# Contexts of 16-wide attention heads turned in 32x32 blocks on VectorE instead of on TensorE, in a chain of three attention layers

## What was changed

The two banks of `probs_v` are now read by VectorE, which turns them in 32x32 blocks on the way to `ot_raw` (`v.transpose`, 128 x 512 float32 each). One reciprocal takes all sums, two multiplications write the divided heads to `ctx_q` in another order of columns, and one more block transpose of 128 x 512, from SBUF to SBUF, gives `ctx_t` (`heads_back`). The units `heads_q` and `heads_t` of TensorE are gone, and so are ScalarE's `probs_v` and `heads_t`. The rows of the five output weights are put in the order that the blocks leave. Of the first loads, ScalarE issues the first column vectors and `own_qkv`; SyncE issues the others as units of its list, most of them behind the first load of x, and the 13 late ones (`loads.rest`) one by one between elements 4 and 7. The lists of all engines have new places and a new order, `START` is new, and `SPREAD` (shifts of single elements) keeps one entry; the unit that makes the masks keeps its place.

```diff
-START = {"l0": 0.0, "l1": 31.8284, "l2": 64.9766}
+START = {"l0": 0.0, "l1": 31.9, "l2": 64.4657}
 SPREAD = {
-    "l0": {1: (0.0007, 1.0001), 3: (-0.0041, 1.0), -4: (-0.0012, 1.0), -2: (0.0, 0.9969)},
...
+    "l0": {-2: (0.0, 0.9969)},
+    "l1": {},
+    "l2": {},
 }
...
+            if kind == "loads":
+                if key == "first":
+                    for dst, src in passes[0]["v_loads"]:
+                        sp.dma_start(dst, src).then_inc(v_loaded, 16)
...
+                    for n in ("other_o", "ff1", "ff2"):
+                        for dst, src in passes[0]["weights"][n][1]:
+                            sp.dma_start(dst, src).then_inc(arrived[n], 16)
+                    for dst, src in mask_loads:
+                        sp.dma_start(dst, src).then_inc(masks_loaded, 16)
+                else:
+                    dst, src = rest_loads[j]
+                    sp.dma_start(dst, src).then_inc(rest_loaded, 16)
...
# ScalarE
-            elif kind == "probs_v":
...
-                copy(ot_raw[key][:, 2 * j:2 * j + 2, :], halves(bank_of(u, ("probs_v", key, 2 * j))[:, :])).then_inc(a_done.sem, 1)
-            elif kind == "heads_t":
...
-                copy(ctx_t[key][:, :, :], halves(bank_of(u)[:, :])).then_inc(a_done.sem, 1)
...
# VectorE
+            elif kind == "probs_v":
...
+                v.transpose(ot_raw[key][:, 2 * j:2 * j + 2, :].rearrange("p g x -> p (g x)"), bank_of(u, ("probs_v", key, 2 * j))[:, :]).then_inc(
+                    d_done.sem, 1)
             elif kind == "heads_rec":
...
-                by_head = bank_of(u, ("heads_q", key, j))[:, :].rearrange("p (h x) -> p h x", h=H)
-                v.reciprocal(rec[key][:, j, :], by_head[:, :, D]).then_inc(recip_ready.sem, 1)
-            elif kind == "heads_q":
...
-                v.tensor_tensor(ctx_q[key][:, j, :].rearrange("p (h d) -> p h d", d=D), by_head[:, :, 0:D],
-                                rec[key][:, j, :, None].broadcast_to((P, H, D)), ALU.mult).then_inc(d_done.sem, 1)
+                v.reciprocal(rec[key][:, :], ot_raw[key][:, :, :].rearrange("p g (b x) -> p (g b) x", x=32)[:, :, D]).then_inc(recip_ready.sem, 1)
+            elif kind == "heads_mul":
...
+                for n in range(2):
+                    ins = v.tensor_tensor(dst[:, n], src[:, n, :, :, 0:D], by[:, n, :, :, None].broadcast_to((P, 2, T // 32, D)), ALU.mult)
+                ins.then_inc(divided.sem, 1)
+            elif kind == "heads_back":
...
+                v.transpose(ctx_t[key][:, :, :].rearrange("p f t -> p (f t)"), ctx_q[key][:, :, :].rearrange("p t c -> p (t c)")).then_inc(
+                    context_ready.sem, 1)
...
# TensorE
-            elif kind == "heads_q":
...
-                for n in range(G):
-                    ins = nc.tensor.transpose(bank[:, n * P:(n + 1) * P], ot_raw[key][:, n, j * P:(j + 1) * P], ident[:, :])
-                ins.then_inc(d_full.sem, 1)
             elif kind == "project_out":
                 arrive(key + "_o")
-                if w.new(a_done, ("heads_t", key, 0)):
-                    pe.wait_ge(a_done.sem, w.value(a_done, ("heads_t", key, 0)))
+                if w.new(context_ready, ("heads_back", key, 0)):
+                    pe.wait_ge(context_ready.sem, w.value(context_ready, ("heads_back", key, 0)))
...
# preparation of the inputs
+    for name in ("L0_xattn_W_aproj", "L0_xattn_Wcproj", "L1_xattn_o_w", "L1_xattn_co_w", "L2_xattn_wo"):
+        a = _np.asarray(inputs[name])
+        inputs[name] = a.reshape(2, 2, HG, D, C).transpose(0, 2, 1, 3, 4).reshape(C, C)
```

More of the change, by code:

```diff
@@ L46 @@
 PASSES = ("l0", "l1", "l2")
-START = {"l0": 0.0, "l1": 31.8284, "l2": 64.9766}
+START = {"l0": 0.0, "l1": 31.9, "l2": 64.4657}
 SPREAD = {
[3 rows of a table removed]
+    "l0": {-2: (0.0, 0.9969)},
+    "l1": {},
+    "l2": {},
 }
-ONCE = ("masks", "weights")
+ONCE = ("masks", "weights", "loads")
 LISTS = {
@@ new lines @@
+            scores_exp.own.9/1.3553 scores_exp.own.12/1.3590 scores_exp.own.8/1.3628 scores_exp.own.10/1.3665
+            probs_v.own.1/1.3724 scores_exp.own.13/1.3893 probs_v.own.2/1.4370 probs_v.own.3/1.4519 project_out.own.0/1.5767
+            context.c.0/1.6209 norm.1.0/1.7289 project_k.other.0/1.7822 project_q.other.0/1.8025 scores_max.other.6/2.2281
+            scores_max.other.7/2.2330 scores_max.other.2/2.2379 scores_max.other.5/2.2428 scores_max.other.1/2.2733
+            scores_max.other.4/2.2856 scores_max.other.0/2.2973 scores_max.other.3/2.3240 negate_t.other.0/2.4322
@@ new lines @@
+            project_v.other.0/2.4688 scores_exp.other.4/2.5275 scores_exp.other.1/2.5717 scores_exp.other.5/2.6159
+            scores_exp.other.7/2.6256 scores_exp.other.6/2.6306 scores_exp.other.3/2.6748 scores_exp.other.2/2.6797
+            scores_exp.other.0/2.6847 probs_v.other.0/2.7409 probs_v.other.2/2.7507 probs_v.other.3/2.7605
+            probs_v.other.1/2.7703 project_out.other.0/2.8809 norm.2.0/3.0906 ff_in.ff.1/3.1471 ff_in.ff.0/3.1889
+            ff_in.ff.3/3.5325 ff_in.ff.2/3.6897 ff_out.ff.0/3.8417 ff_out.ff.1/3.9201 ff_out.ff.2/4.0240 ff_out.ff.3/4.1079
@@ L84 @@
[L84 to L88, removed]
+            norm.0.0/0.3390 project_q.own.0/0.5228 project_k.own.0/0.5390 scores_exp.own.0/1.2719 scores_exp.own.3/1.2803
@@ new lines @@
+            scores_exp.own.2/1.2887 scores_exp.own.1/1.2971 scores_exp.own.4/1.3055 scores_exp.own.7/1.3139
+            scores_exp.own.6/1.3223 scores_exp.own.5/1.3307 scores_exp.own.11/1.3594 scores_exp.own.9/1.3678
+            scores_exp.own.8/1.3762 scores_exp.own.10/1.3846 scores_exp.own.15/1.3932 scores_exp.own.13/1.4016
+            scores_exp.own.14/1.4100 scores_exp.own.12/1.4184 context.c.0/1.7245 norm.1.0/1.7733 project_k.other.0/1.8428
+            project_q.other.0/1.8546 scores_exp.other.4/2.5552 scores_exp.other.5/2.6270 scores_exp.other.1/2.6378
@@ L103 @@
[L103 to L106, removed]
+            stats.0.0/0.1997 norm.0.0/0.2903 split_hi_q.own.0/0.5538 split_rest_q.own.0/0.5642 split_hi_k.own.0/0.5779
@@ new lines @@
+            probs_v.own.1/1.4727 heads_rec.own.0/1.4889 heads_mul.own.0/1.5052 heads_back.own.0/1.5326 project_out.own.0/1.6220
+            stats.1.0/1.6383 norm.1.0/1.6960 split_hi_k.other.0/1.8686 split_hi_q.other.0/1.8868 split_rest_q.other.0/1.8972
+            split_rest_k.other.0/1.9109 split_mid_q.other.0/1.9183 split_mid_k.other.0/1.9260 scores_max.other.6/2.2391
+            scores_max.other.2/2.2519 scores_max.other.5/2.2647 scores_max.other.7/2.2775 scores_max.other.1/2.3053
+            scores_max.other.0/2.3181 scores_max.other.4/2.3309 scores_max.other.3/2.3437 negate.other.0/2.3591
@@ new lines @@
+            negate.other.1/2.3642 negate.other.2/2.3693 negate.other.3/2.3744 negate_t.other.0/2.4409 project_v.other.0/2.5461
+            probs_v.other.1/2.7764 probs_v.other.0/2.8038 heads_rec.other.0/2.8199 heads_mul.other.0/2.8252
+            heads_back.other.0/2.8414 project_out.other.0/2.9306 stats.2.0/2.9469 norm.2.0/3.0541 ff_in.ff.1/3.4469
+            ff_mid.ff.1/3.4915 ff_in.ff.0/3.5188 ff_in.ff.3/3.6619 ff_mid.ff.0/3.6756 ff_in.ff.2/3.7900 ff_mid.ff.3/3.8549
+            ff_mid.ff.2/3.8731 ff_out.ff.0/4.1553 masks.l1.0/1.2
@@ L114 @@
-            split_lo_k.other.0/1.7754 split_lo_q.other.0/1.7879 xb.1.0/2.2633 stats.2.0/3.0474 xb.2.0/3.8390
+            stats.0.0/0.2273 split_lo_k.own.0/0.6201 split_lo_q.own.0/0.6910 xb.0.0/0.7162 mask_probs.own.0/1.2852
+            mask_probs.own.3/1.2944 mask_probs.own.2/1.3037 mask_probs.own.1/1.3130 mask_probs.own.7/1.3271
+            mask_probs.own.4/1.3364 mask_probs.own.6/1.3457 mask_probs.own.5/1.3550 mask_probs.own.11/1.3727
+            mask_probs.own.9/1.3820 mask_probs.own.8/1.3912 mask_probs.own.10/1.4005 mask_probs.own.15/1.4098
@@ L120 @@
-            spill_q.other.1/1.8018 spill_q.other.2/1.8170 stack_k.other.0/1.8598 stack_q.other.0/1.8963 nm_rows.other.0/2.2726
-            store.x.0/4.1190
+            load_x.x.0/0.0000 spill_q.own.0/0.5656 spill_k.own.0/0.5897 spill_k.own.1/0.6164 spill_k.own.2/0.6503
+            spill_q.own.1/0.6598 spill_q.own.2/0.7212 stack_k.own.0/0.7349 stack_q.own.0/0.7897 nm_rows.own.0/1.2038
+            load_c.c.0/1.4592 spill_q.other.0/1.8986 spill_k.other.2/1.9525 spill_k.other.0/1.9620 spill_k.other.1/1.9715
@@ L122 @@
+            spill_q.other.2/1.9810 spill_q.other.1/1.9905 stack_k.other.0/2.0474 stack_q.other.0/2.0852 nm_rows.other.0/2.4497
+            store.x.0/4.1731 loads.first.0/0.03 loads.rest.0/4.00 loads.rest.1/4.25 loads.rest.2/4.50 loads.rest.3/4.75
+            loads.rest.4/5.00 loads.rest.5/5.25 loads.rest.6/5.50 loads.rest.7/5.75 loads.rest.8/6.00 loads.rest.9/6.25
+            loads.rest.10/6.50 loads.rest.11/6.75 loads.rest.12/7.00
         """,
@@ new lines @@
+            scores_exp.own.8/1.4340 scores_exp.own.2/1.4431 scores_exp.own.14/1.4523 scores_exp.own.5/1.4614
```

(121 more changed lines are left out.)

246 lines of the change are left out of this document (81 added, 165 removed), and 2 rows, old and new, of the table SPREAD.

## The program it belongs to

```python
# L0 (B 8, T 256, C 256, H 16, D 16), cut
h = _ln(x, ln1_g, ln1_b)
q, k, v = heads(split(h @ W_attn + b_attn))
att = softmax(where(causal, einsum('bhtd,bhsd->bhts', q, k) * scale, -inf))
x = x + merge(einsum('bhts,bhsd->bhtd', att, v)) @ W_aproj + b_aproj
q = heads(_ln(x, ln1_g, ln1_b) @ Wq + bq); k, v = heads(ctx @ Wk + bk), heads(ctx @ Wv + bv)
x = x + merge(softmax(q k^T * scale) v) @ Wcproj + bcproj
x = x + gelu_tanh(_ln(x, ln2_g, ln2_b) @ W_fc + b_fc) @ W_mproj + b_mproj
# L1: the same shape of work, with a mask given as input, relu, and the norms after the sums
# L2: q = x, k = v = ctx; masked cross-attention, out @ wo + q, norm
# L3: cross-attention with 16 heads of 64, no mask, out @ w_fc + residual, norm
```

## Baseline

| | |
|---|---|
| time, median of 3 runs (lowest to highest) | 4811.43 us (4810.87 to 4811.61) |
| the profiled execution: its time, its span | 4819.19 us, 4817.4 us |
| TensorE matmuls busy | 4665.7 us, 97% of the span, 36479 instructions |
| TensorE weight loads busy (beside the matmuls) | 3761.6 us, 78% |
| VectorE busy | 3353.2 us, 70%, 10821 instructions |
| ScalarE busy | 2622.3 us, 54% |
| GpSimd busy | 1369.9 us, 28% |
| granted TensorE clock, mean | 0.990 |

### Its profile

The page is one execution under the profiler, slowest core; times in us unless marked ns, Lnnn a source line. Parts: engine busy times, 40 slices in busy tenths (PEclk is TensorE's granted clock), DMA queues, the critical chain, the costliest instruction groups (busy, mean ns, idle before and its releaser), DMA issues. The chain is left out here.

```text
span 4817.4 us, 101571 instructions
## 1 busy us (share of the span) xinstructions
PE 4665.7 (97%) x36479; PEld 3761.6 (78%) x36544; DVE 3353.2 (70%) x10821; ACT 2622.3 (54%) x6913; POOL 1369.9 (28%) x1813
## 2 busy tenths in 40 slices
PE   4999999999999999999999999989999999999998
PEld 3788888888887778878788787867777777777776
DVE  3677777777777766766667666656676766767674
ACT  1556656565665445454444544535565656565655
POOL 2343333333333123233332333322121212121212
PEclk8999999999999999999999999999999999999999
DMA  4444444444444344444444444432222222222211
GB/s 142 130 126 141 124 143 126 138 130 129 144 121 143 119 128 131 123 121 132 131 131 118 118 131 123 124 92 65 71 60 68 62 65 66 62 67 61 70 58 32
DMA packets 393288, 513.56 MB, mean 107 GB/s; under 512 B 109136, under 2 KB 360784, under 8 KB 371280
## 3 DMA queue, kind: packets, MB, share of 16 engines
q1 hardware_dynamic: 379008, 490.25, 34.6%
q10 hardware_dynamic: 13776, 16.81, 1.2%
HBM read 266.30 MB, written 236.72 MB: 104 GB/s over the span
## 5 line engine op out<-in xcount | busy, mean ns | idle before, releaser
L756 ACT ACTIVATE probs_own<-bank 128x384 f32<-128x384 f32 (+2 forms) x1280 | 607.3, 570 | 682.0 <-remote 361.2
L1140 PE MATMUL bank<-ht,w_ff 128*128 128x256 f32 x2048 | 493.3, 384 | 2.3 <-ACT ht L675 2.2
L1140 PE MATMUL bank<-w_ff,ffh 128*128 128x256 f32 x2048 | 489.3, 382 | 2.0 <-DVE ffh L1113 1.5
L574 POOL TENSOR_SCALAR veps<-meanvar 128x2 f32<-128x2 f32 x256 | 77.2, 302 | 1408.7 <-DVE meanvar L915 1408.2
L1022 DVE TENSOR_REDUCE nmf_other<-bank 128x4 f32<-128x480 f32 x512 | 311.1, 650 | 158.0 <-PE bank L1140 157.6
L1140 PEld LDWEIGHTS bank<-ht,w_ff 128*128 128x128 f32 x2048 | 372.6, 191 | 58.8 <-issue 12.8
L1140 PEld LDWEIGHTS bank<-w_ff,ffh 128*128 128x128 f32 x2048 | 374.6, 190 | 49.3 <-DVE ffh L1113 2.5
L1140 PE MATMUL bank<-qstack_own,kstack_own 99*128 99x256 bf16 (+2 forms) x2560 | 397.2, 266 | 15.4 <-DMA qstack_own<-nm_t_own 8.8
L1018 DVE CUSTOM_DVE_ANT_0 bank<-bank,mask_rows 128x256 f32<-128x256 f32 x1024 | 393.3, 463 | 13.0 <-PE bank L1140 13.0
L841 ACT ACTIVATE probs_other<-bank,negmax 128x120 f32<-128x120 f32 x1024 | 355.5, 375 | 43.9 <-DVE negmax L1120 43.9
L1140 PE MATMUL bank<-kstack_own,qstack_own 96*128 96x256 bf16 (+2 forms) x3072 | 353.7, 245 | 18.3 <-DMA qstack_own<-q_parts 16.1
(11 more groups left out here) (172 smaller groups left out, 10899.1 us busy)
## 6 DMA issues: line engine op xcount, KB each, us to landing
qstack_own<-q_parts SPq DMA_DIRECT2D x96, 768.0 KB, 7.1
kstack_own<-k_parts SPq DMA_DIRECT2D x64, 768.0 KB, 5.5
qstack_other<-q_parts SPq DMA_DIRECT2D x64, 768.0 KB, 5.8
q_parts<-q_parts_own SPq DMA_DIRECT2D x96, 384.0 KB, 2.6
k_parts<-k_parts_own SPq DMA_DIRECT2D x64, 384.0 KB, 2.6
q_parts<-q_parts_own SPq DMA_DIRECT2D x96, 256.0 KB, 2.2
q_parts<-other_parts SPq DMA_DIRECT2D x64, 384.0 KB, 2.6
other_words<-k_parts SPq DMA_DIRECT2D x64, 360.0 KB, 3.4
```

The source lines that it names most:

```text
L574: nc.gpsimd.tensor_scalar(veps[key][:, :], meanvar[key][:, :, 1], r["norms"][key]["eps"], None, ALU.add).then_inc(veps_ready.sem, 1)
L756: nc.scalar.activation(probs[key][0:rows, j % a.slots, 0:n], bank_of(u)[0:rows, 0:n], ACT.Exp, scale=a.scale).then_inc(a_done.sem, 1)
L1140: return nc.tensor.matmul(out, lhsT, rhs, start=first, stop=True, skip_group_check=True)
```

## A guess before measuring

The prediction took TensorE to bound the kernel, so what leaves it leaves the time as long as VectorE does not fill up. Sum: 4811 - 264 - 15 + 30 = 4562 us, range 4505 to 4635.

## On the chip

New time over old: 0.9958, so close to no change.

| | before | after |
|---|---|---|
| time, median | 4811.69 us | 4791.56 us |
| lowest to highest, 7 runs each | 4810.87 to 4820.19 us | 4789.2 to 4802.45 us |
| ratio, 95% interval | | 0.9958 [0.9947, 0.997] |
| profiled execution: time, span | 4819.19, 4817.4 us | 4792.18, 4790.4 us |

What follows compares the result with a forecast made beforehand.

Steps and rivals of the forecast that it cites:

- That TensorE bounds the kernel: Whole kernel: TensorE is busy 4665.7 of 4817.4 us, so what leaves it leaves the time unless VectorE fills up.
- 264 us off TensorE: All attentions: 1,920 transposes of both kinds leave TensorE, about 0.14 us each, 264 us in all.
- 15 us at the start: Start: with most first loads on SyncE, some 15 us of TensorE's 24.1 us wait for the first `ht` go.
- its reservation: Start: part of the 15 us may come back where the first spills queue behind the loads on SyncE.
- VectorE's price: VectorE, each attention: three added passes over 512 columns at 675 ns, 2.0 us, or 324 us over 160 attentions.
- near 90% busy in the first pass: First pass: VectorE goes from about 1199 to 1330 us while TensorE's stretch shrinks by 106 to about 1490.
- The rival, a transpose of over 3 us: VectorE: a 512-column block transpose takes over 3 us, not 0.7; kernel ends near 4850 us; chance of slower 0.02.
- 30 us for a fuller VectorE: First pass: fixed instruction order on a nearly full VectorE makes TensorE wait; 30 us allowed.
- late banks and late contexts: First pass: what TensorE would wait for with VectorE near 90% busy, within the 30 us allowed.
- nearly nothing in the third pass: Second and third passes: VectorE has more room there, so nearly no added TensorE waiting was allowed.

## Looking back

### Why the prediction was wrong

**The main cause.** The change took about 200 us off TensorE and 16.5 us off the start, but its new lists put GpSimd's `xb` (additions and scalings for the residuals) beside VectorE operations on SBUF that TensorE waits for. Two of these take about three times as long there (the normalization `xh`, 0.41 to 1.35 us; the masking of the probabilities, 0.68 to 1.76), one six times (`nm_parts_own`, a part of the row maxima, 0.19 to 1.14). That gave 136 us back: with the `xb` operations cut to 8 columns the changed kernel took 4645.3 us, 147 less, while the same cut in the kernel before took off 10. Moving two `xb` units in GpSimd's list for the first pass, with all work kept, took off 48 us.

**That TensorE bounds the kernel.** This held before: its matmuls were busy for 4665.7 of 4817.4 us, and each of the 1,920 transposes made a second time cost 0.104 us. After the change it holds for the second pass alone, which went from 50.56 to 48.46 us per element. In the first and third pass TensorE waits in every element, and they went from 46.86 to 47.33 and from 47.87 to 49.07 us.

**264 us off TensorE.** The term was mis-sized. It added the busy times of the four groups of transposes, 0.138 us each. A matmul's record lasts 272 ns while the next one starts 109 ns later, so a group's busy time counts, at the end of each short run, a tail that overlaps with the next group. Measured by making them twice, the transposes were worth 200 us: 64 us of the miss. The Trainium skill, "Perfetto Trace Analysis", section "Identifying the Most-Contended Engine", says that matmul busy time is not a good measure of how close a kernel is to its limit, because pipelined instructions look smaller in the trace. Here it was a bad measure of a group's price as well: twice the transposes of one group made its 101.3 us of busy time 185.2, not 202.6.

**15 us at the start.** Right, and so was its reservation. With only the loads put back on ScalarE the kernel took 4808.1 us, 16.5 more. TensorE's wait for the first evicted `ht` fell from 24.1 to 2.6 us, and some of this came back where the prediction said it might, at the first spills (parts of the queries and keys, written to DRAM) behind the loads on SyncE: the first large one of `q_parts`, 384 KB, took 7.1 us to land instead of 2.6, and TensorE's longest wait for `q_parts` grew from 11.8 to 16.4 us.

**VectorE's price.** Right in itself: a block transpose of 512 columns takes 0.71 us where 0.675 was assumed, 340 us in all where 324 were. VectorE was to be near 90% busy in the first pass. It is busy for 1328 of the 1600 us from 100 to 1700 us, 83%; that the forecast was 1330 is in part chance, since about 80 us of it are what `xh` and `nm_parts_own` took longer, and other old operations became shorter. The rival, a transpose of over 3 us, did not happen.

**30 us for a fuller VectorE.** This is the step that failed. It took the length of VectorE's list as the danger and named late banks and late contexts. With the block transposes halved, which took 110 us off VectorE's busy time, the kernel gained only 16 us, and TensorE waits just 7.9 us for the contexts in the changed kernel. What became late were `xh`, `nm_parts_own` and the masked probabilities (71.1, 31.9 and 51.7 us of TensorE's idle time), since each ran beside a GpSimd tensor operation: the pair of `xh` took 2.43 us instead of 0.83, ending as the two GpSimd operations end. The prediction priced the operations that the change adds, and held all others at their old durations; of the 531 us that VectorE is busy for longer, 203 are on balance old operations that take longer. It also allowed nearly nothing in the third pass, which lost most: 49.07 us per element, and 46.62 with `xb` cut. That the lists of all engines have new places, GpSimd's `xb` among them, was known from the change and was not followed up; and the kernel before had such meetings too, off TensorE's path: VectorE's subtraction of `q_parts_own` took 0.68 us alone and 1.5 us beside one of GpSimd's.

The Trainium skill, "SBUF — State Buffer", section "Who interferes with whom", says that VectorE and GpSimd share a pair of SBUF ports as an exclusive lock: a `tensor_scalar` in a two-port mode contends with GpSimd, a `tensor_tensor` with both inputs in SBUF contends with GpSimd's reads, and the one that issues first keeps the other out for its whole instruction. The traces agree for `nm_parts_own` and the mask multiplication, which are `tensor_tensor` with both inputs in SBUF, and for the block transposes from PSUM: beside GpSimd tensor operations they took 716 ns, against 712 elsewhere. `xh` is a `tensor_scalar` from SBUF to SBUF, but no row shows that it runs in a two-port mode: its 0.41 us for 256 columns are what the multiplication from PSUM takes for as many. That it is this lock and not another hold on SBUF was not measured apart.

**The sum, with measured terms.** 4812 - 200 - 16 + 136 = 4732 us; measured were 4792, 60 more, of which the prediction had allowed 30 for VectorE. The passes show where they lie. The transposes made twice added 2.58, 2.60 and 1.31 us to an element of the three passes; without as much, the kernel before would take 44.28, 47.96 and 46.56 us per element (an estimate). With `xb` cut the changed kernel took 45.54, 48.16 and 46.62. By this estimate `xb` explains the third pass whole, and 40 of the 60 us are the first pass's, 32 times 1.26. There, from 200 to 1400 us, TensorE still waits 12.6 us for `xh`, which runs beside GpSimd's subtraction into `q_parts_own`, and 14.3 us for the transfer of `nm_t_own`, 1.02 us per element together, where the kernel before waits 0.0 and 0.9 us in the whole stretch. Neither was removed by itself, and why the transfer comes late was not tested. Another 9 us are one wait for the mask at the start of the third pass, 10.0 us after 1.3.

### What to carry to other kernels

When a change gives new places to several engines, price the old operations anew: for each VectorE operation on SBUF that the bottleneck waits for, ask which GpSimd operation now runs beside it. A full engine shows in its busy share; this shows only in the mean duration of groups whose work did not change. It costs time only where the bottleneck waits: in the second pass `xh` took 1.29 us beside `xb` as well, and with `xb` cut an element gained just 0.30 us. What one of these transposes was worth on the pipelined TensorE was the distance between starts, 0.109 us (0.104 measured at the end of the kernel), and not the group's busy time over its count, 0.138.

### What the runs showed of the hardware

- A 32x32-block transpose of 128 x 512 float32 on VectorE takes 0.71 us, whether it reads PSUM or SBUF, and 0.45 to 0.46 us for 256 columns; beside GpSimd tensor operations it took 716 ns when it read PSUM, 712 elsewhere.
- In the first pass an `xh` of 0.41 us beside a GpSimd tensor operation took up to 1.35 us, and a 32-column `nm_parts_own` of 0.19 us took 1.14. A mask multiplication of 0.68 us took 1.76 in the third. GpSimd loses too where they meet: the two `xb` operations in `l2` took 1.76 and 1.61 us instead of 1.28.
- 22 us earlier at the first activation were worth 16.5 us at the end of a 4.8 ms kernel.
- A spill of 384 KB issued right behind the first loads on the same queue took 7.1 us to land; with those loads issued by ScalarE it took 2.6 us.
